# Loading the condition and the biases from SP's queue, and the layer norm behind the first layer's inputs

### Which function is being tuned?

```python
# x (16, 512, 512), cond (16, 512); L0
ys = cond / sqrt(512)
d  = rsqrt(einsum('bi,io->bo', ys * ys, W0 * W0) + 1e-8)
x  = x + einsum('bsi,io->bso', x * ys[:, None, :], W0) * d[:, None, :]
# L1, rank 8
c  = layernorm(cond) * gamma + beta
h  = gelu(c @ W1 + bias1)
a1, b1, a2, b2 = split(h @ W2 + bias2)           # each (16, 512, 8); W2 is 512 x 16384
mid = gelu(x @ base_down + (x @ a2) @ b2.T)
x  = x + mid @ base_up.T + (mid @ b1) @ a1.T
```

### What does the change do?

The loads of cond, bias2 and bias1 move from ScalarE's DMA queue to SP's, behind the four pairs of tiles of x and w0. VectorE takes the layer norm's statistics behind the low parts of all four pairs, and its square root and scaling behind the copy of the demodulation products; ScalarE takes its square root behind the fourth pair. TensorE makes step 2, the demodulation products, then the transposes, then step 3, then the sums for d. The two low parts of batch 1 move ahead of the writing of `c_t`.

```diff
@@ sync
             for k in range(NT):
                 sp.dma_start(xt[:, 0, k, :], x[0, k * P:(k + 1) * P, :]).then_inc(x0_in[k], 16)
                 sp.dma_start(w0_raw[:, k, :], w0[k * P:(k + 1) * P, :]).then_inc(w0_in[k], 16)
+            sp.dma_start(cond_sb, cond).then_inc(cond_in, 16)
+            sp.dma_start(bias2_sb, bias2).then_inc(bias2_in, 16)
+            sp.dma_start(parts[P - 1:P, :], bias1).then_inc(bias1_in, 16)
@@ tensor
             first_layer_start()
             first_layer_step(1)
+            first_layer_step(2)
+            pe.wait_ge(ys2_ready, 1)
+            pe.wait_ge(w0_sq_ready, NT)
+            for k in range(NT):
+                last = pe.matmul(parts_ps[k * ROWS:(k + 1) * ROWS, :], ys2[:, k, :], w0_sq[:, k, :], start=True, stop=True)
+            last.then_inc(d_parts_done, 1)
             pe.wait_ge(ident_ready, 2)
             pe.wait_ge(ln_done, 1)
             for k in range(NT):
                 last = pe.transpose(c_ps[:, k * NB:(k + 1) * NB], cond_n[:, cols(k)], ident[0:NB, 0:NB])
             last.then_inc(c_tr, 1)
-            pe.wait_ge(ys2_ready, 1)
-            pe.wait_ge(w0_sq_ready, NT)
-            for k in range(NT):
-                last = pe.matmul(parts_ps[k * ROWS:(k + 1) * ROWS, :], ys2[:, k, :], w0_sq[:, k, :], start=True, stop=True)
-            last.then_inc(d_parts_done, 1)
-            first_layer_step(2)
+            first_layer_step(3)
             add_d_groups()
-            first_layer_step(3)
@@ scalar
             act.dma_start(vec_sb[:], vecs).then_inc(vecs_in, 16)
-            act.dma_start(cond_sb, cond).then_inc(cond_in, 16)
-            act.dma_start(bias2_sb, bias2).then_inc(bias2_in, 16)
-            act.dma_start(parts[P - 1:P, :], bias1).then_inc(bias1_in, 16)
...
                 act.activation(w0_sq[:, k, :], w0_raw[:, k, :], ACT.Square).then_inc(w0_sq_ready, 1)
-                if k == 0:
-                    act.wait_ge(ln_var, 1)
-                    act.activation(stats[:, 9:10], stats[:, 8:9], ACT.Sqrt).then_inc(ln_std, 1)
+            act.wait_ge(ln_var, 1)
+            act.activation(stats[:, 9:10], stats[:, 8:9], ACT.Sqrt).then_inc(ln_std, 1)
@@ vector
+            input_low(0)
+            dve.wait_ge(ys_ready, 1)
+            dve.wait_ge(zeroed, 3)
+            dve.tensor_tensor(ys2[:, :, 0:NB], ys[:], ys[:], ALU.mult).then_inc(ys2_ready, 1)
+            input_low(1)
+            input_low(2)
+            input_low(3)
             dve.wait_ge(cond_in, 16)
             link(dve.bn_stats(stats[:, 0:6], cond_sb))
             link(dve.bn_aggr(stats[:, 6:8], stats[:, 0:6]))
             dve.tensor_scalar(stats[:, 8:9], stats[:, 7:8], LN_EPS, None, ALU.add).then_inc(ln_var, 1)
-            input_low(0)
-            dve.wait_ge(ys_ready, 1)
-            dve.wait_ge(zeroed, 3)
-            dve.tensor_tensor(ys2[:, :, 0:NB], ys[:], ys[:], ALU.mult).then_inc(ys2_ready, 1)
+            dve.wait_ge(d_parts_done, 1)
+            dve.tensor_copy(d_parts, parts_ps).then_inc(d_parts_ready, 1)
             dve.wait_ge(ln_var, 1)
             link(rsqrt(stats[:, 10:11], stats[:, 8:9], stats[:, 9:10], ln_std, stats[:, 11:12]))
             dve.tensor_scalar(cond_n, cond_sb, stats[:, 6:7], stats[:, 10:11], ALU.subtract, ALU.mult).then_inc(ln_done, 1)
-            input_low(1)
-            input_low(2)
-            input_low(3)
+            for k in range(2):
+                xs_low(1, k)
             dve.wait_ge(c_tr, 1)
...
             dve.tensor_tensor(c_rows, c_rows, by_tile(beta), ALU.add).then_inc(c_ready, 1)
-            dve.wait_ge(d_parts_done, 1)
-            dve.tensor_copy(d_parts, parts_ps).then_inc(d_parts_ready, 1)
-            for k in range(2):
-                xs_low(1, k)
```

### Where does the old version spend its time?

How to read it: one execution, slowest core, us unless ns; L and a number is a source line. 1 busy time by engine, 2 the same in 40 slices (tenths; PEclk the granted TensorE clock), 3 DMA queues, 4 the chain that set the end, 5 groups by cost and what they waited for, 6 DMA issues and landing times.

```text
span 136.2 us, 2118 instructions; the slowest of 8 cores (134.3 to 136.2 us)
## 1 busy us (share of the span) xinstructions
PE 123.4 (91%) x799; PEld 83.0 (61%) x799; DVE 101.7 (75%) x252; ACT 40.7 (30%) x73; POOL 10.6 (8%) x20
## 2 busy tenths in 40 slices
PE   6969999999999999999996999699999999967740
PEld 6946585867576767676663657147566588535420
DVE  3899769928999999945166939999999549547331
ACT  2649934466003111137100920551700110000000
POOL 7886000000000000000000000000000000000000
PEclk9999999999999999999999999856999999999985
DMA  4999999999999999999999999999999999999974
GB/s 131 171 290 296 339 281 293 339 301 334 313 344 330 322 351 287 345 335 320 330 325 330 320 327 330 330 332 337 349 325 334 320 337 339 334 314 238 373 271 161
DMA packets 9391, 42.15 MB, mean 309 GB/s; under 512 B 1027, under 2 KB 1027, under 8 KB 5414
## 3 DMA queue, kind: packets, MB, share of 16 engines
q1 hardware_dynamic: 9184, 41.95, 95.5%
q10 hardware_dynamic: 198, 0.08, 0.3%
HBM read 39.93 MB, written 2.10 MB: 308 GB/s over the span
## 4 chain that ended last, share of the span: by engine, by line
PE 47%; DMA 40%; DVE 7%; ACT 1%; issue 1%; SPq 1%; DVEq 0%; ACTq 0%
DMA late_ring<-in_w 23%; PE ps L314 12%; DMA w_sb<-in_w 12%; PE ps L318 11%; PE ps L315 11%; PE ps L405 6%; DMA xt<-in_x 5%; DVE w_lo L703 3%; DVE products L750 2%; PE ps L413 1%; PE ps L395 1%; PE ps L462 1%; PE ps L508 1%; PE ps L515 1%; DVE fac_rows L763 1%
## 5 line engine op out<-in xcount | busy, mean ns | idle before, releaser
L314 PE MATMUL ps<-xs_hi,w_hi 128*128 128x512 f32 x60 | 25.9, 432 | 1.2 <-DVE xs_lo L703 1.2
L750 DVE SCALAR_TENSOR_TENSOR products<-w_ring,h_rows 128x512 f32<-128x512 f32 x40 | 24.7, 689 | 0.0
L318 PE MATMUL ps<-xs_hi,w_lo 128*128 128x512 f32 x60 | 24.2, 403 | 0.3 <-DVE w_lo L703 0.3
L315 PE MATMUL ps<-xs_lo,w_hi 128*128 128x512 f32 x60 | 24.1, 402 | 0.0
L314 PEld LDWEIGHTS ps<-xs_hi,w_hi 128*128 128x128 f32 x60 | 11.7, 195 | 11.5 <-issue 6.1
L405 PE MATMUL ps<-w_ring,hidden 128*32 128x256 f32 (+2 forms) x232 | 17.3, 422 | 0.0
L318 PEld LDWEIGHTS ps<-xs_hi,w_lo 128*128 128x128 f32 x60 | 11.7, 195 | 3.4 <-DVE w_lo L703 0.7
L315 PEld LDWEIGHTS ps<-xs_lo,w_hi 128*128 128x128 f32 x60 | 11.7, 195 | 2.3 <-issue 0.2
L314 PE MATMUL ps<-x_hi,down_hi 128*128 128x512 f32 x32 | 13.0, 407 | 0.0
L762 DVE CAST part_hi<-ps 128x512 fp32r<-128x512 f32 (+2 forms) x9 | 4.6, 514 | 10.8 <-PE ps L405 6.5
L318 PE MATMUL ps<-x_hi,down_lo 128*128 128x512 f32 x32 | 12.5, 391 | 0.0
(11 more groups left out here) (118 smaller groups left out, 169.7 us busy)
## 6 DMA issues: line engine op xcount, KB each, us to landing
w_ring<-in_w SPq DMA_DIRECT2D x21, 1024.0 KB, 17.7
late_ring<-in_w SPq DMA_DIRECT2D x5, 1024.0 KB, 22.6
w_sb<-in_w SPq DMA_DIRECT2D x3, 1024.0 KB, 16.6
w_raw<-in_w SPq DMA_DIRECT2D x3, 1024.0 KB, 17.4
out<-xt SPq DMA_DIRECT2D x8, 256.0 KB, 6.2
xt<-in_x SPq DMA_DIRECT2D x4, 256.0 KB, 7.1
w_raw<-in_w SPq DMA_DIRECT2D x4, 256.0 KB, 7.4
xt<-in_x SPq DMA_DIRECT2D x2, 512.0 KB, 9.8
```

The costliest lines, as they stand in the source:

```text
L314: pe.matmul(bank, w[0], m[0], start=start, stop=False)
L315: pe.matmul(bank, w[0], m[1], start=False, stop=False)
L318: return pe.matmul(bank, w[1], m[0], start=False, stop=stop)
L750: dve.scalar_tensor_tensor(out=products[:, summed[0] % NB], in0=homes[HOME[slot]][:, g * DIM:(g + 1) * DIM], scalar=1.0, in1=h_rows[:, b], ...
```

### How fast was the old version?

| | before |
|---|---|
| time, median of 3 runs | 148.2 us (148.1 to 148.41) |
| span of the profiled execution, slowest core (core 6) | 136.2 us |
| spans of all cores | 134.3 to 136.2 us |
| PE busy | 123.4 us (91%) |
| DVE busy | 101.7 us (75%) |
| ACT busy | 40.7 us (30%) |
| DMA queue q1, share of 16 engines | 95.5%, 41.95 MB |
| chain that ended last | PE 47%, DMA 40%, DVE 7% |
| in that chain | a wait of 30.66 us for the DMA into late_ring issued at 99.39 us |

### What was expected?

The DMA queue was taken to bound the kernel nearly throughout; TensorE's 3.1 us lateness was all absorbed, with 0.1 us gained or lost at the start, giving 148.2 us, range 147.4 to 149.3.

### Did it help?

Change in run time: +2.1%.

| | before | changed |
|---|---|---|
| time, median | 148.15 us (148.1 to 148.41, 4 runs) | 151.28 us (151.13 to 151.85, 4 runs) |
| ratio | | 1.0211, 95% interval 1.0189 to 1.0234 |
| span of the profiled execution, slowest core | 136.2 us | 149.6 us (its own time 151.4 us) |
| granted clock of the profiled cores | 0.958 to 0.999 | 0.809 to 0.830 |
| chain that ended last | PE 47%, DMA 40% | PE 87%, DMA 4% |

The change costs 3.1 us. In this kernel the cores of one execution can have either clock, pair by pair, so spans are compared only between cores at about the same clock.

A forecast was written before the change was run, and what follows sets the result against it.

The forecast's parts named there:

- TensorE would stand idle at the transposes: At the transposes, TensorE idles from 17.6 to about 20.4 us awaiting VectorE and stays 2.6 to 3.1 us late.
- the loads' new queue would change next to nothing: On SP's queue, three small loads add about 1.3 us of issuing in front of loads that stand in a backlog anyway.
- A start a few tenths earlier: At the start, without three loads on ScalarE's queue, the first x and w0 tiles may land a few tenths earlier.
- The step that failed is the first: Nearly the whole kernel is DMA-bound, so a start change counts fully only by moving loads or outlasting TensorE's later idle time.
- the sum's last term: TensorE's later idle time, 1.4 us in 80:90 and 3.2 us in 120:130, 4.6 us together, takes up the 3.1 us delay.
- The way to end slower that was named: Idle 2.8 us before the transposes drops the clock, costing about 3 us; TensorE 6 us late, kernel 149.6 us.

### Why was the prediction wrong?

The prediction was 148.2 us in a range of 147.4 to 149.3, with no change as the likeliest; the changed kernel took 151.28 us, 2.1% more than before.

The main cause of the 3.1 us: on cores whose TensorE is granted 0.81 nearly throughout, and these set the time, TensorE is the bound (87% of the chain that ended last). There the changed kernel makes it wait 2.25 us for VectorE, which does the layer norm's rsqrt and cond_n (the normalized cond that TensorE transposes) only behind the copy of the demodulation products, and 9 of the 12 such cores that were profiled then run at a clock of 0.50 for a few us. The median spans of such cores: 146.2 us before; 145.4 with the layer norm's last steps put ahead of the copy, so that the wait is gone (0.8 gained by all the rest of the change); 147.55 with the pause filled by products of zeros (the wait, 2.15); 148.9 as changed (the lost clock, 1.35). The time moves by a little more than the 2.7 us of these medians, as the slowest of eight cores sets it and the stretch at 0.50 is unequal: in the profile of the changed kernel the core that kept 0.81 from 20 to 25 us took 147.1 us, the five with a mean of 0.60 to 0.62 there took 148.5 to 149.2, and the two at 0.50 took 149.4 and 149.6.

Point by point:

- That TensorE would stand idle at the transposes, behind the copy and the layer norm's short steps, was right. 2.8 us were forecast, and 2.25 measured: cond_n took 0.53 us and not the 1.10 read before the change.
- That the loads' new queue would change next to nothing held: with the three loads put back on ScalarE's queue, and the new order kept, low-clock cores took 148.7 us beside 148.9.
- A start a few tenths earlier was too small, and laid to the wrong thing. The products of the second tiles start at 9.07 us, not 10.22. Some 0.3 us of that is a tile of x that landed late on that core of before; on core 0 of the same profile they start at 9.92. The rest, 0.8 to 0.9, comes of the layer norm's steps off VectorE's early list: with the loads put back on ScalarE's queue these products start at 9.11, while with only TensorE's order changed, and the layer norm left early on VectorE, they start at 9.91.
- The step that failed is the first: "the DMA queue bounds this kernel from its first microseconds to nearly its end". At the full clock the outcome was as forecast, 132.4 us before and 132.6 changed on one chip, wait and all, but with little room: the 30.66 us that the chain of before spends on its last load are that load's time from issue to landing, while TensorE waited 1.4 us in all for the loads into late_ring on that core; and on a changed core at 0.98 the chain is already mostly TensorE's products. For the cores that set the time the step does not hold. At 0.81 the changed kernel is bound by TensorE, and for the kernel before the spans say the same, 146.2 us beside 132.3 at the full clock, though no profile shows its chain there. The profile beside the prediction gave the hint: a span of 136.2 us and times of 148.2 us lie 12 us apart, and the forecast passed over it. An execution of before of 148.13 us had a slowest span of 146.3 us at a clock of 0.82; the trace that was read belonged to a faster one.
- With it fell the sum's last term, that 4.6 us of TensorE's idle time (from 80 to 90 and from 120 to 130 us) would take up the delay of 3.1. In the changed kernel TensorE idles only 1.1 us from 80 to 90 us and nothing from 120 to 130. What idle time is left in its late part are waits for VectorE's fac_rows and mid, 4.4 us in all (2.7, 1.1 and 0.6), which answer TensorE's own products and so move along with it; a core of before at 0.97 has the same three (2.7, 1.1 and 0.7).
- The way to end slower that was named, a lower clock behind the pause, is part of what happened: the clock fell to 0.50 between 20 and 25 us. It was priced 3 us, from a fall from the full clock; from 0.81 it is worth 1.35 in the median, and the pause's own 2.15 us were taken for absorbed.

On the two clocks. A core at 0.50 is at 1.2 GHz, the lower level; from 15 to 30 us it came only behind the wait of 2.25 us, on none of the 16 profiled cores of the two variants where that was filled or absent (six of them at 0.82), and not on every core that waited. What decides it between two waiting cores is not known. The Trainium skill, in "TensorE: Matmul & The Clock Gate", Part 1, says that the array's clock is gated to 1.2 GHz by default and that activity releases it; the trace agrees as far as 0.50 came behind a pause and went again, to 0.81 from 25 to 30 us, under unbroken products. 0.81 is between the levels. The Trainium skill, in the same page (Seeing it yourself), tells of a peak-current limiter that takes a whole die of four cores to 13/16 of the clock, 81.2%, once three cores of the die run dense products. The value agrees with the 0.81 here; the extent does not always: in one execution of the changed kernel all of cores 4 to 7 stood at 0.81 to 0.83 beside cores 0 to 3 at 0.97 to 0.99, but in one of before cores 6 and 7 stood at 0.82 beside 4 and 5, of the same die, at 0.98 to 0.99. Here it comes in pairs of cores, and the measurement decides.

What stays open. Whether the change also makes 0.81 more frequent: on one chip 8 of 24 executions of before had cores below 0.91, and all 16 of three variants of the changed kernel; on another 6 of 7 and 9 of 9; on a third none of before's 17 and none of the 12 with only TensorE's order changed. The first count is far apart, but no run isolates a reason. On the third chip the kernel with only TensorE's order changed had a median clock of 0.957 beside 0.973, and stretches near 0.81 from 15 us on, on cores whose mean was still above 0.94.

### What carries over to other kernels?

Before reading what bounds a kernel, lay the time beside the span of the profiled execution: some 1.8 us apart is normal here, and 12 us meant that the trace showed another clock than the runs that were timed, and another bound. Idle time of an engine counts as slack only if what ends it does not itself wait for that engine. And when work is moved behind a wait on a shared in-order engine, move the part that someone waits for ahead of the copy that nobody needs yet: that order was worth 3.5 us here on cores at 0.81.

### What did the runs show of the hardware?

- Pairs of cores (0 and 1, 2 and 3, and so on) share a granted clock, near 0.82 or near 0.98, in a few executions between (0.85, 0.91), and can differ from other pairs in one execution, also on the same die: 146.2 or 132.3 us for the same program. In none of the executions on record was one core of a pair below 0.91 and the other above.
- How often the lower one is met differed on three chips: in 6 of 7 executions of before on one, 8 of 24 on another, 0 of 17 on a third.
- Of 12 profiled cores of the changed kernel already at 0.81, a pause of 2.25 us brought 0.50 on 9 and not on 3, and in one execution core 4 fell and its neighbour core 5 did not (148.9 and 147.6 us). With the pause filled by products of zeros it came on none of 8 profiled cores, two of them at 0.82.
